# Windowed attention with the probabilities turned on VectorE and the score and value matmuls cut into smaller tiles

## What was changed

- The probabilities are turned by VectorE in blocks of 32 x 32, from SBUF to SBUF. TensorE's transposes into the score bank and ScalarE's copy from there are gone.
- A score matmul takes one head: 64 rows of contraction, 32 queries, 64 keys. The two heads go to two banks of 128 x 256, and the key tile has no zeros. There are 32 score matmuls a unit where there were 16.
- A value matmul contracts 32 rows (one window of tokens) where it contracted 64, for the window before and the own one in turn, and its columns are both heads' (4 x 2 x 32 = 256). The four windows of a tile lie in four groups of 32 rows and write four banks. There are 8 value matmuls as before.
- The tokens are turned by one transpose of 128 x 128 a unit.
- The banks 2 to 5 are shared by the turned queries and keys, the scores, the turned tokens and the values; the waits that keep them apart are new.
- GpSimd adds the two halves of each head's squares, and VectorE sums the remaining 32 of 64, one slot later than before.
- The calls within a slot are put in another order on each engine.

```diff
-    TURN_LAG, SCORE_LAG, WEIGH_LAG, COPY_LAG, VALUE_LAG, OUT_LAG = 4, 5, 6, 7, 10, 11
-    KEYS_LAG, ADD_LAG, NORM_LAG, SCALE_LAG = 3, 1, 2, 3
+    TURN_LAG, SCORE_LAG, WEIGH_LAG, VALUE_LAG, OUT_LAG = 4, 5, 6, 10, 11
+    KEYS_LAG, ADD_LAG, NORM_LAG, SCALE_LAG = 5, 1, 2, 3
...
-        RAW_A, RAW_B, TURN, SCORE, Z_A, Z_B, OUT, FFN = range(8)
+        RAW_A, RAW_B, OUT, FFN = 0, 1, 6, 7
+        SHARED = 2
+        Q_BANK, K_BANK, SCORE = SHARED, SHARED + 1, SHARED + 2
...
             def turn(u, j):
...
-                    pe.wait_ge(windows_ready, u.g + 1)
-                else:
-                    pe.wait_ge(q_ready, u.g + 1)
+                    need(pe, z_ready, u.g + TURN_LAG - VALUE_LAG)
+                    need(pe, rows_ready, u.g + TURN_LAG - KEYS_LAG)
...
+            def take_shared(s):
...
+                if s - TURN_LAG < TOTAL:
+                    pe.wait_ge(k_ready, s - TURN_LAG + 1)
...
+            def turn_rows(u):
...
+                t, own = u.pair // 2, u.pair % 2
+                first = PAD + t * P - (0 if own else W)
+                pe.transpose(psum[:, SHARED, N // 2:N // 2 + P], xs[:, u.n % 2, first:first + P], ident[:]) \
+                    .then_inc(rows_turned, 1)
...
             def scores(u):
...
-                need(pe, p_ready, u.g - 1)
-                pe.matmul(psum[:, SCORE, :], identb[:], mask[:], start=True, stop=True)
+                need(pe, z_ready, u.g + SCORE_LAG - VALUE_LAG)
...
+                for h in range(2):
+                    pe.matmul(psum[:, SCORE + h, :NT * GK], identb[:], mask[:], start=True, stop=True)
                 for t in range(NT):
                     for w in range(4):
-                        q0 = t * P + w * W
-                        last = pe.matmul(psum[W * w:W * w + W, SCORE, t * P:(t + 1) * P],
-                                         q_t[:, u.two, q0:q0 + W], k_t[:, u.two, :, q0:q0 + GK],
-                                         start=False, stop=True, skip_group_check=True)
+                        for h in range(2):
+                            q0, rows = t * P + w * W, slice(DH * h, DH * h + DH)
+                            last = pe.matmul(psum[W * w:W * w + W, SCORE + h, t * GK:(t + 1) * GK],
+                                             q_t[rows, u.two, q0:q0 + W], k_t[rows, u.two, q0:q0 + GK],
+                                             start=False, stop=True, skip_group_check=True)
...
-            def turn_probs(u):
...
-                for t in range(NT):
-                    last = pe.transpose(psum[:, SCORE, t * P:(t + 1) * P], probs[:, u.four, t * P:(t + 1) * P], ident[:])
...
-            def values(u):
...
+            def values(u, s):
...
+                pe.wait_ge(p_turned, GROUP * (u.group + 1))
+                if s - SCORE_LAG < TOTAL:
+                    pe.wait_ge(centred, s - SCORE_LAG + 1)
+                for own in range(2):
+                    for w in range(4):
+                        rows = slice(W * w, W * w + W)
+                        last = pe.matmul(psum[:, SHARED + w, 0:N // 2], rows_of[rows, u.n % 2, u.member, own, :],
+                                         probs_t[rows, u.group % 2, 2 * u.member + own].rearrange("p a h q -> p (a h q)"),
+                                         start=own == 0, stop=own == 1)
...
                 turn(unit_at(s, TURN_LAG), 0)
+                turn(unit_at(s, TURN_LAG), 1)
                 scores(unit_at(s, SCORE_LAG))
-                values(unit_at(s, VALUE_LAG))
-                turn(unit_at(s, TURN_LAG), 1)
+                project_out(unit_at(s, OUT_LAG))
                 ffn_first(s)
-                project_out(unit_at(s, OUT_LAG))
-                turn_windows(unit_at(s, KEYS_LAG))
-                turn_probs(unit_at(s, WEIGH_LAG))
+                take_shared(s)
+                turn_rows(unit_at(s, KEYS_LAG))
+                values(unit_at(s, VALUE_LAG), s)
                 ffn_second(s)
...
-            def copy_probs_t(u):
...
-                act.copy(k_t[0:DH, u.two, 0, W:], psum[0:DH, TURN, :])
-                act.copy(k_t[DH:P, u.two, 1, W:], psum[DH:P, TURN, :]).then_inc(k_ready, 1)
...
+                    act.copy(k_t[:, u.two, W:], psum[:, K_BANK, :]).then_inc(k_ready, 1)
...
             def add_squares(u):
...
-                dve.wait_ge(squared[1], u.g + 1)
+                dve.wait_ge(halved, u.g + 1)
...
-                                  sq[:, u.two, :].rearrange("p (a d) -> p a d", d=DH), AX.X, ALU.add).then_inc(summed, 1)
+                                  sq[:, u.two, :].rearrange("p (a s d) -> p a s d", s=2, d=DH // 2)[:, :, 0, :],
+                                  AX.X, ALU.add).then_inc(summed, 1)
...
+            def turn_probs(u):
...
+                dve.wait_ge(weighed, u.g + 1)
...
+                dve.transpose(probs_t[:, u.group % 2, :, u.member].rearrange("p b h q -> p h b q"),
+                              probs[:, u.four, :].rearrange("p (h b q) -> p h b q", h=2, q=W)).then_inc(p_turned, 1)
...
-                invert_norms(s, 0, 1)
                 add_up(unit_at(s, WEIGH_LAG))
                 invert_variance(batch_at(s, 3), 0, 1)
                 invert_sums(unit_at(s, WEIGH_LAG))
+                add_squares(unit_at(s, ADD_LAG))
                 multiply(unit_at(s, 0), 0)
...
                 centre(unit_at(s, SCORE_LAG))
...
+                turn_probs(unit_at(s, WEIGH_LAG))
...
-                add_squares(unit_at(s, 0))
...
+            def halve_squares(u):
...
+                pool.wait_ge(squared[1], u.g + 1)
+                pool.wait_ge(squared[0], u.g + 1)
+                x = sq[:, u.two, :].rearrange("p (a s d) -> p a s d", s=2, d=DH // 2)
+                pool.tensor_tensor(x[:, :, 0, :], x[:, :, 0, :], x[:, :, 1, :], ALU.add).then_inc(halved, 1)
...
                 scale(unit_at(s, SCALE_LAG))
+                halve_squares(unit_at(s, 0))
```

More of the change, by code:

```diff
@@ L527, in layers @@
     GROUP = 4
-    PAD = GK + W
+    PAD = W
     M_BATCH = 4
@@ L549, in layers @@
         scales = sb("scales", [P, 2, DH])
-        mask = sb("mask", [P, N], BF16)
+        mask = sb("mask", [P, NT * GK], BF16)
         identb = sb("identb", [P, P], BF16)
@@ L561, in layers @@
         q_t = sb("q_t", [P, 2, N])
-        k_t = sb("k_t", [P, 2, 2, W + N])
+        k_t = sb("k_t", [P, 2, W + N])
         top = sb("score_max", [P, 2, 8])
@@ L566, in layers @@
         probs = sb("probs", [P, 4, N])
-        probs_t = sb("probs_t", [P, 2, NW, GROUP, W])
-        windows = sb("windows", [P, 2, NW + 2, C])
-        z_t = sb("z_t", [P, 2, 2, GROUP, P])
+        probs_t = sb("probs_t", [P, 2, NT * 2, GROUP, 2, W])
+        rows_of = sb("rows_of", [P, 2, NT, 2, C])
+        z_t = sb("z_t", [P, 2, GROUP * 2, P])
         xf = sb("xf", [P, N])
@@ L591, in layers @@
         q_turned, k_turned, q_ready, k_ready = sem("q_turned"), sem("k_turned"), sem("q_ready"), sem("k_ready")
-        windows_turned, windows_ready = sem("windows_turned"), sem("windows_ready")
+        rows_turned, rows_ready = sem("x_rows_turned"), sem("x_rows_ready")
         scored, maxed, centred, exped = sem("scored"), sem("maxed"), sem("centred"), sem("exped")
         added_up, inverted, weighed = sem("added_up"), sem("inverted"), sem("weighed")
-        p_turned, p_ready = sem("p_turned"), sem("p_ready")
+        halved, p_turned = sem("halved"), sem("p_turned")
         zed, z_ready, y_done, att_added = sem("zed"), sem("z_ready"), sem("y_done"), sem("att_added")
@@ L599, in layers @@
         f_squared, var_ready, var_copied = sem("f_squared"), sem("var_ready"), sem("var_copied")
-        rstd_step, rows_ready, rows_turned = sem("rstd_step"), sem("rows_ready"), sem("rows_turned")
+        rstd_step, rstd_spread, rstd_turned = sem("rstd_step"), sem("rstd_spread"), sem("rstd_turned")
         f_scaled, ln_done = sem("f_scaled"), sem("ln_done")
@@ L634, in m_piece_at @@
             return None
[L636 to L640, removed]
         def need(eng, semaphore, count):
@@ L650, in _ @@
         def _(sp):
-            for dst, src in ((base[:], rotary), (sq[:, 0, :N], window_mask)):
+            for dst, src in ((base[:], rotary), (sq[:, 0, :NT * GK], window_mask)):
                 sp.dma_start(dst, src).then_inc(consts_loaded, 16)
@@ L716, in turn @@
                     pe.wait_ge(scaled, u.g + 1)
-                    pe.wait_ge(windows_ready, u.g + 1)
-                else:
-                    pe.wait_ge(q_ready, u.g + 1)
+                    need(pe, z_ready, u.g + TURN_LAG - VALUE_LAG)
+                    need(pe, rows_ready, u.g + TURN_LAG - KEYS_LAG)
+                    if u.g < VALUE_LAG:
+                        need(pe, k_ready, u.g)
                 src = rot_a[:, u.a_buf].rearrange("p (t a d) -> p t a d", t=NT, a=2)
                 for t in range(NT):
-                    last = pe.transpose(psum[:, TURN, t * P:(t + 1) * P], src[:, t, j, :], ident[:])
```

(116 more changed lines are left out.)

## The program it belongs to

```python
DIM, DEPTH, HEADS, DIM_HEAD, WINDOW = 128, 6, 16, 64, 32
def local_attention(q, k, v):
    bq, bk, bv = (t.reshape(b, h, n // w, w, d) for t in (q, k, v))
    def look(t):                       # the window before, then the own one
        p = jnp.pad(t, ((0, 0), (0, 0), (1, 0), (0, 0), (0, 0)))
        return jnp.concatenate([p[:, :, :nw], p[:, :, 1:]], axis=3)
    bk2, bv2 = (look(bk), look(bv))
    mask = (it < jb) | (it > jb + w) | (jb == -1)
    sim = jnp.einsum('bhwie,bhwje->bhwij', bq, bk2) * QK_SCALE
    sim = jnp.where(mask, -jnp.finfo(sim.dtype).max, sim)
    attn = jax.nn.softmax(sim, -1)
    out = jnp.einsum('bhwij,bhwje->bhwie', attn, bv2)
def attn_layer(x, Wqkv, qs, ksc, Wo):
    q, k, v = jnp.split(x @ Wqkv, 3, -1)          # then split into heads
    q, k = l2norm(q) * qs, l2norm(k) * ksc        # then the rotary tables
    return merge_heads(local_attention(q, k, v)) @ Wo
for i in range(DEPTH):
    x = attn_layer(shift_tokens(x), ...) + x
    x = ffn_layer(shift_tokens(x), ...) + x
```

## Where the time went without the edit

| | before |
|---|---|
| median of 3 runs | 4276.3 us (4266.06 to 4277.83) |
| profiled execution, its own time | 4266.41 us |
| its span | 4264.5 us |
| granted clock of TensorE, mean | 0.967 |
| busy, TensorE matmul | 3918.1 us (92%), 39488 instructions |
| busy, TensorE weight load | 3133.1 us (73%) |
| busy, VectorE | 3127.1 us (73%) |
| busy, ScalarE | 2713.3 us (64%) |
| busy, GpSimd | 2074.0 us (49%) |

### Profiler output for the unedited kernel

One profiled execution on the slowest core, in us unless ns is written; L12 is line 12 of the kernel. 1 busy time (PEld: TensorE's weight loads), 2 busy tenths in 40 slices (PEclk: granted clock), 3 DMA queues, 4 the chain that ended last, 5 costly groups with the idle time before them and its releaser, 6 DMA issues. The chain is left out here.

```text
span 4264.5 us, 102196 instructions
## 1 busy us (share of the span) xinstructions
PE 3918.1 (92%) x39488; PEld 3133.1 (73%) x39488; DVE 3127.1 (73%) x7181; ACT 2713.3 (64%) x4894; POOL 2074.0 (49%) x1217
## 2 busy tenths in 40 slices
PE   3777778999999999999999999999999999999997
PEld 2555556877877877777777777778787787777774
DVE  5655538887778777777787778777877777778772
ACT  0343445767677676767777676767767676767763
POOL 1000006656565565556565555655555655656550
PEclk7787889999999999999999999999999999999998
DMA  3222210000000000000000000000000000000000
GB/s 110 73 69 69 69 35 11 2 2 2 7 7 2 16 2 2 12 2 16 2 1 7 7 2 16 2 2 12 2 17 1 2 6 7 2 7 2 2 2 20
DMA packets 70639, 66.61 MB, mean 16 GB/s; under 512 B 5374, under 2 KB 65020, under 8 KB 70140
## 3 DMA queue, kind: packets, MB, share of 16 engines
q1 hardware_dynamic: 70156, 60.00, 5.1%
HBM read 38.76 MB, written 21.23 MB: 14 GB/s over the span
## 5 line engine op out<-in xcount | busy, mean ns | idle before, releaser
L1264 POOL TENSOR_TENSOR rot_a<-rot_a,rot_b 128x1024 f32<-128x1024 f32 x384 | 908.0, 2365 | 314.8 <-DVE rot_b L1085 311.3
L1281 POOL TENSOR_TENSOR probs<-probs,rden 128x512 f32<-128x512 f32 x384 | 400.4, 1043 | 1187.5 <-DVE rden L1153 1187.5
L706 PE MATMUL psum<-wqk,xs 128*128 128x256 f32 x3072 | 748.1, 387 | 83.3 <-ACT xs L920 42.2
L791 PEld LDWEIGHTS psum<-z_t,m_of 128*128 128x128 f32 x6144 | 734.4, 192 | 115.9 <-issue 114.4
L973 ACT COPY z_t<-psum 128x512 f32<-128x512 f32 x768 | 412.3, 589 | 625.5 <-PE psum L773 625.5
L1085 DVE TENSOR_TENSOR rot_a<-psum,rotary_table 128x512 f32<-128x512 f32 x768 | 526.6, 686 | 347.7 <-ACT sq L936 341.0
L791 PE MATMUL psum<-z_t,m_of 128*128 128x128 f32 x6144 | 749.6, 275 | 0.0
L706 PEld LDWEIGHTS psum<-wqk,xs 128*128 128x128 f32 x3072 | 568.6, 192 | 234.0 <-issue 115.6
L1273 POOL TENSOR_TENSOR rot_a<-rot_a,rnorm 128x1024 f32<-128x1024 f32 x384 | 730.7, 1903 | 0.0
L936 ACT ACTIVATE sq<-psum 128x512 f32<-128x512 f32 x768 | 448.0, 599 | 280.5 <-PE psum L706 280.4
L722 PE MATMUL psum<-ident,rot_a 128*128 128x128 f32 x3072 | 484.8, 280 | 49.7 <-ACT windows L958 49.0
(11 more groups left out here) (131 smaller groups left out, 6028.3 us busy)
## 6 DMA issues: line engine op xcount, KB each, us to landing
att_scratch<-att_parts SPq DMA_DIRECT2D x48, 384.0 KB, 3.3
att_stacked<-att_scratch SPq DMA_DIRECT2D x32, 576.0 KB
wqk<-w_qkv SPq DMA_DIRECT2D x24, 256.0 KB, 3.3
wvt<-w_vt SPq DMA_DIRECT2D x6, 512.0 KB, 4.4
wo<-w_o SPq DMA_DIRECT2D x6, 512.0 KB, 5.6
out<-x_rows SPq DMA_DIRECT2D x8, 256.0 KB, 3.5
w<-w SPq DMA_DIRECT2D x6, 341.0 KB
w<-w SPq DMA_DIRECT2D x12, 64.0 KB
```

Source lines behind the costliest of these rows:

```text
L706: last = pe.matmul(psum[:, RAW_A + half, i * 2 * P:(i + 1) * 2 * P], xs[:, u.n % 2, PAD + t * P:PAD + (t + 1) * P], wqk[:, u.pair].rearran ...
L791: last = pe.matmul(psum[:, OUT, u.member * P:(u.member + 1) * P], m_of[:, u.layer % 2, h, GROUP * second + i, :], z_t[:, u.two, h, i, :], ...
L1264: pool.tensor_tensor(a, a, b[:, :, ::-1, :], ALU.add).then_inc(rotated, 1)
L1281: pool.tensor_tensor(p, p, rden[:, u.two, :].unsqueeze(2).broadcast_to([P, 8, GK]), ALU.mult) \
```

## Timing with the edit

The kernel now needs 5.4% more time.

| | before | changed |
|---|---|---|
| median | 4272.3 us (4 runs, 4266.1 to 4277.8) | 4503.9 us (4 runs, 4501.9 to 4518.0) |
| ratio to before | | 1.0545, 95% interval 1.052 to 1.0569 |
| profiled span | 4264.5 us | 4502.6 us |
| granted clock of TensorE, mean | 0.967 | 0.945 |

What follows compares the result with a forecast made beforehand. The prediction took TensorE's instruction stream as the bound. Its savings summed to 0.85 us a pair, 1.6 by columns alone; weighing these it took 1.0 us off each of 384 pairs, giving 3890 us, range 3680 to 4200.

Steps and rivals of the forecast that it cites:

- The kernel is bound by TensorE's instruction stream: In the six layers, TensorE sets the time: busy 968 us in the stretch from 2000 to 3000 us.
- 384 units x 1.0 us: Over all head pairs: a pair falls from 9.1 to 8.1 us, 384 us off the kernel's time.
- by columns alone: Score matmuls on TensorE: 64 short instructions costed only by columns take 0.3 us; 1.1 us was taken instead.
- stays near 7.2 us and its waits become the next limit: VectorE, per pair: a 0.7 us transpose is added, the sum of squares falls from 1.21 to about 0.68 us.
- The slow case of the forecast: Score instructions no faster than 34 ns each, plus shared-bank waits of half a microsecond a pair: about 4400 us; slower 0.12.

## Review

### Why the prediction was wrong

**The main cause of the slowdown is a small VectorE instruction that the change moved under GpSimd's work.** The clamp of the sums of squares, a tensor_scalar on 128x32, took 175 ns before (8 of 192 took longer) and 1107 ns on the mean after, because it now comes when GpSimd is scaling or halving, and stands still until that instruction ends: 185 of 192 clamps ended 0.03 to 0.05 us after one. With a tensor_reduce in its place, which doesn't stand still, the kernel took 4335 us instead of 4504: 169 us of the 232 lost. With only the clamp's call moved in the kernel before, the time rose from 4277 to 4388 us. The forecast costed the new and resized operations, but not the new order of the old ones, and took durations as belonging to the instruction.

**"The kernel is bound by TensorE's instruction stream" was the step that failed.** Even with the clamp replaced the kernel stood 445 us above the forecast 3890, so the clamp is not all of the miss. The bound was read from 968 us busy in 1000. With half of the output projection left out, 340 us of TensorE's work, the kernel before got only 40 us faster, or 88 us if all of the time went with the lower granted clock of that run. So time taken from TensorE did not come off the end one for one, as 384 units x 1.0 us had it. The busy share is partly made by overlap: that run took some 98 us in 1000 from the output projection's row, and the union of TensorE's busy time fell by 51 us only. In each slot the work goes round from the projection over ScalarE's squares and VectorE's multiplications, maxima and centring back to TensorE; that this round sets the pace fits the runs and was not shown step by step. VectorE showed 78% busy, yet 142 us of standing still there cost 112 us.

**The sizes were mostly right, which did not help.** The 64 short score instructions took 0.86 us, where 1.1 was taken; the bound "by columns alone", 0.3 us, does not follow from the rows, since half of the columns of the 1.08 us before are 0.54 us. The values took 1.15 us where 1.06 was taken; the transposes and the copy of the probabilities went. By the rows of single groups TensorE lost 0.22 (scores), 0.60 (turned probabilities) and about 0.15 us (tokens) a unit, 0.97 in all where 1.0 was used; its union of busy time fell less, from 968/108 = 9.0 to 871/102 = 8.5 us a unit. VectorE's transpose was 0.70 us as forecast, its sum of squares 0.65 us, GpSimd's new addition 1.27 us where 1.04 was taken.

**That VectorE's load "stays near 7.2 us and its waits become the next limit"** was half right: with the clamp replaced VectorE was busy 772 us in 1000, 7.3 us a unit, and waited 111 us for ScalarE's squares, 99 before. What was missed is that VectorE's time already had a price: with the clamp replaced, cutting the transpose from 703 to 203 ns, 192 us in all, brought 97 us.

**The slow case of the forecast had one of its two parts.** It named short score matmuls that go out no faster than before, and waits of half a microsecond a unit on the shared banks, about 4400 us together. The matmuls went out fast. The wait came: TensorE stood still ahead of the values for VectorE's centring, 58 us in 1000, 0.57 us a unit. But with the clamp replaced it was 0.18 us a unit, so most of it was the clamp's delay passed on. Letting half of the values go ahead of the centring, with the clamp as it was, cut the wait to 15 us in 1000 and made the kernel 64 us slower; that edit also made the values slower, so what the shared banks cost by themselves stays open.

**What stays open:** with the clamp replaced the kernel is 61 us above the one before, though it has less work on TensorE. Candidates are the later place of the squares' sum, the rest of the new order, the waits on the shared banks, and the lower clock (0.949 over the span against 0.967, worth 81 us at most if all of the time went with it). They were not told apart, and the clamp was not put back in its old place in the changed kernel.

### What to carry to other kernels

When a change reorders calls, list the small VectorE instructions that read and write SBUF only, and see what GpSimd does at the moment each lands in. A duration that grows several times in "busy" and ends with a GpSimd instruction is a wait in disguise. Here the tensor_scalar and the scalar_tensor_tensor stood still, and a reduction in the same place went through. Before a saving on the busiest engine is multiplied by the number of units, ask whether that engine's busy share or the round through all engines sets the pace; leaving out a known piece of its work measures the price. Mend such a wait first and price the rest afterwards: the same cut of VectorE's transpose was worth nothing with the clamp standing still and 97 us with it replaced.

### What was unexpected of the hardware

- A tensor_scalar and a scalar_tensor_tensor on 128x32 floats in SBUF took 1107 and 1127 ns on the mean where GpSimd was mostly working, the tensor_scalar up to 1801 ns, and about 175 ns where it was not; a tensor_reduce in the same place took 173 to 186 ns. VectorE's transpose of 128x512 took 700 to 712 ns in 384 cases, most of them beside a running GpSimd instruction.
- A GpSimd instruction that followed back to back did not hold the waiting clamp: in 97 of the 185 clamps that stood still in the changed kernel the next one had started already when the clamp ended, 0.03 to 0.05 us after the first.
- 64 recorded float32 matmul instructions with 64 rows, 32 columns of weights and 64 moving columns, eight side by side, took 0.86 us, 13 ns each, where 32 with 128 rows and 128 moving columns, four side by side, took 1.08 us, 34 ns each.
